# The middle rounds of a four-layer graph kernel written out, and filler products on TensorE in its closing

## The diff under test

The loop over g becomes a Python loop on all five engines, so the five `together` stand one behind the other in each stream, with constants where registers were. On TensorE a new function `keep_busy(n)` issues n products of the 16-bit identity with itself into a bank of PTP that nobody reads; `closing` calls it in eight places, 421 products in all.

```diff
             together((2, 2), (1, 1), (0, 0))
-            with pe.Fori(1, B - 2) as g:
+            for g in range(1, B - 2):
                 together((g + 2, g + 2), (g + 1, g + 1), (g, g))
...
+            def keep_busy(n):
+                for _ in range(n):
+                    pe.matmul(PTP[:, 0:128], identb[:, :], identb[:, :], start=True, stop=True)
...
                 heads_turned(L2, last[0], 0)
+                keep_busy(25)
                 projections(L2, last[0], 0)
...
                 query_rows(L2, last[0])
+                keep_busy(63)
                 mask_products(L2, last[0], 0)
...
                 spread(0)
+                keep_busy(122)
                 heads_turned(L3, last[0], 0)
...
                 query_rows(L3, last[0])
+                keep_busy(98)
                 mask_products(L3, last[0], 0)
                 products(L3, last[0], 0, 0)
                 products(L3, last[0], 0, 1)
+                keep_busy(11)
                 products(L3, last[0], 1, 0)
...
+                keep_busy(47)
                 products(L3, last[0], 5, 0)
                 products(L3, last[0], 5, 1)
+                keep_busy(23)
                 products(L3, last[0], 6, 0)
                 products(L3, last[0], 6, 1)
+                keep_busy(32)
                 products(L3, last[0], 7, 0)
```

More of the change, by code:

```diff
@@ L556, in _ @@
             together((2, 2), (1, 1), (0, 0))
-            with sp.Fori(1, B - 2) as g:
+            for g in range(1, B - 2):
                 together((g + 2, g + 2), (g + 1, g + 1), (g, g))
@@ L847, in _ @@
             together((2, 2), (1, 1), (0, 0))
-            with pool.Fori(1, B - 2) as g:
+            for g in range(1, B - 2):
                 together((g + 2, g + 2), (g + 1, g + 1), (g, g))
@@ L1403, in _ @@
             together((2, 2), (1, 1), (0, 0))
-            with act.Fori(1, B - 2) as g:
+            for g in range(1, B - 2):
                 together((g + 2, g + 2), (g + 1, g + 1), (g, g))
@@ L2425, in _ @@
             together((2, 2), (1, 1), (0, 0))
-            with dve.Fori(1, B - 2) as g:
+            for g in range(1, B - 2):
                 together((g + 2, g + 2), (g + 1, g + 1), (g, g))
```

## The program it belongs to

```python
x, adj = normal((8, 1024, 128)), bernoulli(1/64, (8, 1024, 1024)).astype(int32)
def L0(hidden, adj, a):                      # L1 is the same with a_0 .. a_3
    e = leaky(einsum('kd,bid,bjd->kbij', a, hidden, hidden), 0.2)
    alpha = full(NEG)
    for k in 1, 2, 3, 4: alpha = where(adj == k, e[k-1], alpha)
    return softmax(alpha) @ hidden
def L2(x, adj, W, b, att_src, att_dst):      # 4 heads of 32
    xp = (x @ W.T + b) split in heads
    s = leaky(a_src[..., None, :] + a_dst[..., :, None], 0.2)
    return softmax(s where adj > 0 or on the diagonal, else -inf) @ xp
def L3(x, adj, time, W, a):                  # 8 heads of 16, time is adj
    h = x @ W[h]
    e = leaky(e_i[..., None] + e_j[..., None, :], 0.2) * exp(-0.1 * (max(time) - time))
    return elu(softmax(e where adj != 0, else -inf) @ h)
for L in (L0, L1, L2, L3): x = layernorm(x + L(x, adj, ...))
```

## The kernel as it stood

| what | value |
|---|---|
| profiled execution, its span | 1512.97 us, 1511.2 us |
| PE, DVE, ACT, POOL busy | 92%, 84%, 75%, 39% of the span |
| from 500 to 1250 us, PE, DVE, ACT busy | 721.5, 661.7, 587.2 of 750 us |
| TensorE clock granted, 250 to 1360 us | 0.99 to 1.00 of full |
| 1360-1368, 1376-1380 us | 0.50, 0.50 |
| 1420-1428, 1436-1444 us | 0.50, 0.50 |
| 64 products of layer 3, most of 1340-1470 us | 3.04 us |
| 64 products of layer 3, heads 5, 6, 7 (from 1474.72 us) | 4.62, 4.40, 4.48 us |
| the same stretch, VectorE busy 1460-1480 us | 19.77 of 20 us |
| instruction queues q8 and q14 | 2.59 and 0.49 MB |

### One profiled run, no edit

One profiled execution on the slowest core, in us unless ns is written; L12 is line 12 of the kernel. 1 busy time (PEld: TensorE's weight loads), 2 busy tenths in 40 slices (PEclk: granted clock), 3 DMA queues, 4 the chain that ended last, 5 costly groups with the idle time before them and its releaser, 6 DMA issues. The chain is left out here.

```text
span 1511.2 us, 46310 instructions
## 1 busy us (share of the span) xinstructions
PE 1386.5 (92%) x18300; PEld 1163.5 (77%) x18300; DVE 1263.0 (84%) x2677; ACT 1127.7 (75%) x1410; POOL 583.2 (39%) x758
## 2 busy tenths in 40 slices
PE   7899999999999989999899998999899998987673
PEld 4566978788787978879787887879688796877673
DVE  3447889998899889998799987999789988897697
ACT  5467769885897859985698857978599867975292
POOL 1221342525253541544325252445425535261314
PEclk9899999999999999999999999999999999997886
DMA  3203033120613125040431206122160403201050
GB/s 127 74 1 120 27 91 93 56 87 6 168 30 101 42 59 144 2 140 7 105 94 57 86 6 156 43 73 70 39 164 1 141 7 85 43 29 57 5 127 16
DMA packets 53804, 105.01 MB, mean 69 GB/s; under 512 B 15569, under 2 KB 32082, under 8 KB 52562
## 3 DMA queue, kind: packets, MB, share of 16 engines
q1 hardware_dynamic: 53586, 101.93, 24.4%
HBM read 37.95 MB, written 4.19 MB: 28 GB/s over the span
## 5 line engine op out<-in xcount | busy, mean ns | idle before, releaser
L959 ACT ACTIVATE arena<-Q,kbig 128x1024 fp8e4<-128x1024 f32 x480 | 513.6, 1138 | 50.1 <-PE op L2618 45.9
L2502 PE MATMUL sp<-xT,aT 128*128 128x512 f32 x512 | 253.6, 619 | 22.7 <-DVE nmax L1471 14.1
L1682 DVE TENSOR_TENSOR arena<-arena,mask 128x768 int32<-128x768 int32 (+1 forms) x288 | 258.3, 910 | 4.9 <-ACT arena L959 4.4
L646 POOL TENSOR_TENSOR MVf<-MVf,RSf 128x136 f32<-128x136 f32 (+1 forms) x80 | 71.2, 890 | 406.2 <-DVE MVf L1644 367.8
L1471 DVE CUSTOM_DVE_ANT_0 arena<-sp,arena 128x1024 f32<-128x1024 f32 x128 | 156.1, 1220 | 85.6 <-ACT arena L879 83.0
L2592 PE MATMUL pj<-PCf,mask 128*128 128x136 bf16 (+1 forms) x3072 | 205.9, 228 | 12.2 <-issue 11.2
L603 POOL TENSOR_SCALAR vare<-mv 128x1 f32<-128x1 f32 x128 | 63.3, 494 | 395.2 <-DVE mv L1499 395.1
L2592 PEld LDWEIGHTS pj<-PCf,mask 128*128 128x128 fp8e4 x3072 | 199.5, 98 | 18.6 <-issue 15.9
L2613 PE MATMUL op<-PCf,arena 128*128 128x102 bf16 x4096 | 202.6, 210 | 9.6 <-DVE arena L1682 9.4
L1666 DVE TENSOR_SCALAR arena<-Q,kneg 128x1024 fp8e4<-128x1024 f32 x288 | 208.0, 779 | 2.0 <-PE op L2618 0.9
L2613 PEld LDWEIGHTS op<-PCf,arena 128*128 128x128 fp8e4 x4096 | 195.9, 98 | 13.1 <-issue 10.7
(11 more groups left out here) (134 smaller groups left out, 2014.8 us busy)
## 6 DMA issues: line engine op xcount, KB each, us to landing
Q<-QR SPq DMA_DIRECT2D x96, 512.0 KB, 6.4
adj_in<-in_adj_dram SPq DMA_DIRECT2D x64, 512.0 KB, 5.8
mask<-maskN SPq DMA_DIRECT2D x8, 1024.0 KB, 5.3
XA<-in_x_dram SPq DMA_DIRECT2D x8, 512.0 KB, 5.6
out_dram<-y_out SPq DMA_DIRECT2D x7, 512.0 KB, 8.2
mask<-maskN SPq DMA_DIRECT2D x8, 128.0 KB, 3.7
out_dram<-y_out SPq DMA_DIRECT2D x2, 256.0 KB, 2.3
att<-in_L_gnn_a_dram SPq DMA_DIRECT2D x16, 0.1 KB, 1.6
```

The source lines that it names most:

```text
L959: act.activation(G[:, h % 2, j, :], Q[n % NQ][:, :], ACT.Relu, scale=STEEP, bias=kbig[:, j, h:h + 1], saturate=False).then_inc(s.relu_done, 1)
L1682: dve.tensor_tensor(G_bits[:, h % 2, words], G_bits[:, h % 2, words], mask_bits[:, words], ALU.bitwise_and).then_inc(s.g_ready, 1)
L2502: pe.matmul(SP[:, n * HALF:(n + 1) * HALF], aT[:, 128 * i:128 * i + 128], xT[:, n * HALF:(n + 1) * HALF], start=True, stop=False)
```

## Measured

The changed kernel took 1499.15 us (median of 6 runs, 1497.52 to 1501.56) against 1514.16 us of the kernel before (6 runs, 1509.19 to 1520.53). The ratio is 0.99, with a 95% interval of 0.9874 to 0.9927. The profiled execution took 1500.61 us, its span 1498.8 us. The traces are of one execution each.

The account below looks back on a forecast made before the run. TensorE was taken to set the pace in the middle rounds, busy 721.5 of 750 us. Terms -13 - 2.5 - 1.4 + 5 gave about -12 us, so 1501 us, with 1494 to 1508 us 8 times in 10.

Parts of the forecast that it names:

- 13 were forecast: Five middle rounds written out: 868.3 us at the straight pace, 15 us less, of which 13 us were counted.
- The reserve for other waits: Middle rounds: other waits may take some of the 15 us, so only 13 us were counted.
- the excess: Middle rounds: 176.70 us each in the loop against 173.66 us without a jump, mostly idle TensorE around each jump back.
- The strongest way to the other side: Longer streams stall on instruction loading as often, fillers stay at 115 ns each, time 1519 us; no chance of its own given.
- -2.5, -1.4 and +5 us: Closing's three terms: layer 2's first mask products, the last head's products, and the loss from the 122 products.
- the loss behind the flag's spread: Closing: the 122 products start layer 3's turned rows near 1429.6 instead of 1421.94 us; 5 us lost on the path.
- the gain of the last head: End of the closing: the last head's products fall from 4.48 to 3.04 us, 1.4 us won at the very end.
- Layer 2's first mask products at full clock: Closing: 63 products ahead keep the clock full; mask products fall from 7.01 to about 4.5 us, 2.5 us won.
- The 122 products behind the flag's spread: Closing: start at half clock near 1420.4 us and take some 9 us, about 40 slow, the rest fast.
- What comes back after them: Closing, behind the 122 products: layer 3's projections run faster and win back some 2.5 us.
- heads 5 and 6 give nothing: Closing: heads 5 and 6 wait for VectorE, which is full there, so they give no gain.
- 57 ns at full clock: Filler price estimated from eight 16-bit products of 128 columns in 0.61 us; 115 ns at half clock.

## Looking back

### Why the prediction was right, and where its steps were not

**The main cause.** Written out, the middle rounds lose the stall at each jump back: in the profiled executions the five rounds fell from 883.49 to 871.54 us, 11.95 us, where 13 were forecast and the span fell by 12.4. The forecast took this from one round that no jump had interrupted, 173.66 us against 176.70 in the loop; afterwards the five rounds were 174.3 us each on average. The reserve for other waits was right: TensorE's waits for VectorE's Z rose from 4.3 to 6.1 us over the five rounds, and a wait of 1.7 us for GpSimd came up in one of them.

**Whose stall it was.** The prediction put the excess down mostly to idle time of TensorE around each jump back. The trace bears this out: two gaps at each of four jumps, 9.8 us in all, of the 15.2 us by which the five rounds exceeded five times the uninterrupted one. Behind the gaps the granted clock fell as well (0.50 from 736 to 742 us), and sixteen products that take 2.05 us at full clock took 3.4 to 3.7 us at three of the jumps, which the prediction left out. It left out VectorE's jump too. With only TensorE's loop written out the kernel took 1508.3 us against 1508.5, because VectorE, idle for 1.27 us at its own jump, then held TensorE up (a wait of 2.60 us in place of 1.16). With all engines but TensorE written out it took 1513.56 against 1515.5 us. With TensorE and VectorE together it took 1500.05 against 1515.5 us, and five rounds 869.28 us, no more than with all five engines written out: these two jumps are all that shows. Counted by the median span, either alone won 2.0 us, which isn't clear of the spread of the runs, and both together 16.8. They overlap in time, so that taking either away alone uncovers the other.

**What the stall is.** TensorE stood still in the middle of eight products that no semaphore parts, at the same instruction after each jump. Counting in registers isn't it: the loop's first trip, with registers but no jump ahead of it, took 163.11 us over a stretch that took 162.89 us with constants. Five loops of one trip, without a jump back, took 1498.73 us. So the stall comes with the jump. This agrees with the Trainium skill, "Runtime: NRT & Kernel Launch", Instruction fetch mechanics: instructions are fetched ahead in sequence, and a taken branch to a target that isn't held has to wait for its fetch. That the engines wait for a fetch is argued from there; the runs here show the stall and its place. The strongest way to the other side, that the longer streams would stall on loading as often, didn't come: the gaps are gone from the trace, and the instruction queue moved 2.46 MB against 2.59 MB.

**The closing.** The forecast summed -2.5, -1.4 and +5 us to +1.1; measured, it went from 245.92 to 246.67 us, +0.75. In five other kernels without fillers the closing took 245.23 to 247.27 us, so in all the fillers did nothing that stands out. That the sum came so near is luck: the loss behind the flag's spread was forecast 1.6 us too large, and the gain of the last head, 1.4 us, did not come. The terms:

- Layer 2's first mask products at full clock: 7.01 us became 4.51 us, and the stage 2.31 us shorter. Forecast 2.5. The same stage without fillers took from 57.58 to 59.18 us in six executions, against 56.87, so between 0.7 and 2.3 us are the fillers'.
- The 122 products behind the flag's spread (two turns on TensorE that wait for a maximum of VectorE's): forecast to last 9 us and to put layer 3's turned rows off by 7.7 us. They lasted 8.95 us, and from layer 2's end to the turned rows it took 7.31 us longer.
- What comes back after them was mis-sized: 2.5 us forecast, 3.91 us measured (17.70 to 13.79 us up to the mask products), so the net loss was 3.4 us and not 5. Late as they are, both halves of the rows are ready, so that the wait of 0.69 us between them is gone, and TensorE runs at full clock (1.00 from 1414 to 1421 us, where the kernel before had 0.50 from 1420 to 1428 us). With the same 122 products ahead of the spread, in the idle time, the turned rows came 7 us earlier, but the clock fell again (0.73 from 1408 to 1412 us) and the 17.70 us were back. The closing took 243.92 us, 2.75 less, and the kernel 1497.58 us; a plain loss of 7 us would have left 1491 to 1493 us.
- The last head's products, forecast to give 1.4 us at the very end, gave nothing in the stretch to the end of the span (22.95 and 23.08 us). They ran in 3.04 us in place of 4.48, but only their first half is waited for. VectorE reads the second half after its own steps for the first, in both kernels at once after L1713. The kernel before (VectorE's timeline), then the kernel after:

```profile
1490.05 0.58 DVE L1653 TENSOR_REDUCE RSf<-op 128x136 f32<-128x408 f32 x1 [1.94 <-PE op L2613]
...
1492.98 0.42 DVE L1713 TENSOR_SCALAR UVf<-UVf 128x512 f32<-128x512 f32 x1
1493.32 0.58 DVE L1653 TENSOR_REDUCE RSf<-op 128x136 f32<-128x408 f32 x1
```

```profile
1477.36 0.58 DVE L1653 TENSOR_REDUCE RSf<-op 128x136 f32<-128x408 f32 x1 [1.78 <-PE op L2618]
...
1480.31 0.42 DVE L1713 TENSOR_SCALAR UVf<-UVf 128x512 f32<-128x512 f32 x1
1480.64 0.58 DVE L1653 TENSOR_REDUCE RSf<-op 128x136 f32<-128x408 f32 x1
```

The first half was read 1.80 us after the products' start in the kernel before (1488.25 to 1490.05) and 1.64 us after it in the kernel after (1475.72 to 1477.36). That heads 5 and 6 give nothing was forecast and so it was: from the mask products to the last head's products 48.61 and 48.57 us.

- The 98 products ahead of layer 3's mask products stand in no term of the forecast. Those mask products fell from 7.20 to 4.88 us, but the products behind them then waited 1.25 us for VectorE, where they had not waited before, and the next half 1.65 in place of 1.35 us; the same 48.61 and 48.57 us hold this gain too.

**The time.** The forecast of 1501 us took about 12 us off 1512.38; measured beside the change, the kernel before took 1514.16 and the kernel after 1499.15 us. The time with the rounds written out hardly differed between two chips: without fillers it was 1498.73 and 1501.82 us on a chip where the kernel before took 1508.5, and 1500.05 us, with TensorE's and VectorE's rounds written out, on one where it took 1515.5. The size of the gain is that of the loop's stalls, which vary.

**The price of a filler.** The prediction estimated 57 ns at full clock from eight products in 0.61 us, which by plain division are 76 ns each, so the 57 doesn't follow from that row alone. It held: 98 of them took 5.63 us at a granted clock of 1.00, 57 ns each. The Trainium skill, "TensorE: Matmul & The Clock Gate", Wait — 56ns, not 53.3ns?, gives 55 to 56 ns for back-to-back products of 128 columns at full clock; the trace agrees within 2 ns.

### What to carry to other kernels

Where a long loop body runs on several engines, measure one round that no jump interrupts against one that does, and write out at once every engine whose stall reaches the bottleneck: one alone only uncovers the next (about 2 us of span for either here, 16.8 us for both). Filler products are worth what the work behind them gains minus what they hold up: they have to stand in the wait that they fill, ahead of the instruction that waits, and a gain at their place counts only if the reader of that work isn't busy anyway. Even in the wait they brought little here: with the 122 products moved there the closing took 243.92 us in one execution, 1.3 us less than the shortest without fillers.

### What was not expected

- The stall at a jump isn't constant. With TensorE's loop alone kept, the second gap was 1.72, 2.24, 1.75 and 3.39 us at the four jumps of one execution. The runs' spread went with it: the kernel before ranged over 16.4 us on one chip (1502.75 to 1519.12, 29 runs), the rounds written out over 3.5 us (1501.21 to 1504.71, 10 runs) on the same chip. No kernel without TensorE's jump back ranged over more than 5.3 us; the one with TensorE's loop alone ranged over 9.2 us.
- Fillers too late by a whole wait still gave back more than half of what they cost: +7.31 us, then -3.91 us. Behind them the halves of the rows were ready and the next short steps ran at full clock.
